# Adjacency two tiles ahead, a later mean, later waits for low key parts, one search pass a row, in a two-step graph kernel

### What is the reference?

```python
h = relu(layernorm(x)); Xf = Xb = Xa = h; Z = 0
S = adj + eye(n)
Rf = S / S.sum(axis=1, keepdims=True).clip(1e-12)
Rb = S / S.sum(axis=0).clip(1e-12)[:, None]
for s in range(2):
    logits = (Xa @ W1) @ W2 @ (Xa @ W3).T
    # per row: keep the largest logits up to a softmax mass of 0.9,
    # softmax again over those that are kept
    A = top_p_softmax(logits, 0.9)
    Xf, Xb, Xa = Rf @ Xf, Rb @ Xb, A @ Xa
    Z = Z + (Xf @ U1[s] + Xb @ U2[s] + Xa @ U3[s])
out = x + layernorm(h + Z) * gamma + beta
```

### Which lines change?

`LEADS[0]` falls from 3 to 2, so one adjacency tile fewer stands in the prologue and the attention of tile 29 in step 0, which had none, now has one beside it; `FIRST_ADJ` spreads the eight pieces of the first tile over the six half tiles of logits. The mean of step 0 is read after both halves of tile 0 are evacuated. Between the steps, the mean goes to another PSUM bank, TensorE makes it after the first value product, and waits for the low parts only there; VectorE sums the keys ahead of the last group's low parts. ScalarE runs one search pass in each of rows 2 to 15.

```diff
@@ -36,7 +36,7 @@
 PER_PART = T // PARTS
 BUFS = 3
 BODY = (T - 5) // BUFS
-LEADS = (3, 1)
+LEADS = (2, 1)
 POINTS = (2, 3)
 AIMS = ((12.0, 14.0), (16.0, 16.0, 16.0, 18.0))
 ROUNDS_OF_8 = (5, 6)
@@ -59,6 +59,7 @@
 PASSES = tuple(1 + 2 * n for n in POINTS)
 SHARE = (0.95, 0.9)
 PASS_AT = ((0, 2, 3, 4, 5), (0, 1, 2, 3, 4, 5, 6))
+FIRST_ADJ = ((0, 1), (2,), (3,), (4,), (5,), (6, 7))
 V_OUT = 6
 INVERT_AT = 1
 V_DVE = T // 2
@@ -91,8 +92,7 @@
             self.wait()
             self.eng.sem_clear(self.sem)
             self.k = 0
-PASS_IN_V = {v: tuple((0, k) for k in (2 * v - 4, 2 * v - 3) if k < PASSES[1]) for v in range(2, 6)}
-PASS_IN_V.update({6 + k: ((1, k),) for k in range(PASSES[1])})
+PASS_IN_V = {2 + u * PASSES[1] + k: (u, k) for u in range(2) for k in range(PASSES[1])}
 
 
 def build(nc, x, adj_t, W1T, W2, W3, U1, U2, U3, gamma, beta, out):
@@ -208,6 +208,7 @@
         tr = ps("tr", [P, 2, BANK])
         acc = ps("acc", [P, BANK])
         sx = ps("sx", [P, BANK])
+        mean_at = (acc[:, 0:D], logits[:, 2, 0:D])
 
         x_loaded = [sem(f"x_loaded{k}") for k in range(2 * PARTS)]
         w_loaded = sem("w_loaded")
@@ -743,7 +744,8 @@
                 if v >= V_DVE:
                     values(v)
                 else:
-                    for u, k in PASS_IN_V.get(v, ()):
+                    if v in PASS_IN_V:
+                        u, k = PASS_IN_V[v]
                         search_pass(1, u, u, k)
             attend(1)
             inverse_std(T - 2)
@@ -785,7 +787,7 @@
             def mean_weights(s):
 
                 pe.wait_ge(key_summed, s + 1)
-                nc.tensor.matmul(acc[:, 0:D], key_sum[:, :], wq_t, start=True, stop=True).then_inc(mean_full, 1)
+                nc.tensor.matmul(mean_at[s], key_sum[:, :], wq_t, start=True, stop=True).then_inc(mean_full, 1)
 
             def logit_rows(s, t, b, nth, half):
 
@@ -878,8 +880,6 @@
                 if v + 1 < T:
                     value_rows(v + 1)
                 pe.wait_ge(v_xt_ready, v + 1)
-                if v == 0:
-                    pe.wait_ge(mean_row_read, 2)
                 for j in range(3):
                     r = 3 * v + j
                     if r >= 2:
@@ -892,6 +892,10 @@
                         ins = nc.tensor.matmul((sx, acc)[r % 2][:, :], xt[:, v % 2, which * P:(which + 1) * P],
                                                u_all[:, j, c, :], start=c == 0, stop=c == DC - 1)
                     ins.then_inc(v_full, 1)
+                    if r == 0:
+                        pe.wait_ge(k_done, 2 * NGROUP)
+                        pe.wait_ge(q_done, 2 * NGROUP)
+                        mean_weights(1)
 
             pe.wait_ge(w_loaded, 16 * 3)
             for c in range(DC):
@@ -912,9 +916,8 @@
                     logit_rows(0, u, u, 1, half)
                     if u == 0 and half:
                         mean_weights(0)
-                    adj_piece(0, 0, 2 * u + half)
-            for k in range(2 * BUFS, NPIECE):
-                adj_piece(0, 0, k)
+                    for k in FIRST_ADJ[2 * u + half]:
+                        adj_piece(0, 0, k)
             for u in range(1, LEADS[0]):
                 for k in range(NPIECE):
                     adj_piece(0, u, k)
@@ -926,13 +929,12 @@
             transpose_group(1, 0)
             for g in range(NGROUP):
                 project(1, g)
-            pe.wait_ge(k_done, 2 * NGROUP)
-            pe.wait_ge(q_done, 2 * NGROUP)
             pe.wait_ge(p_xt_ready, 4 * NGROUP)
-            mean_weights(1)
             value_rows(0)
             for v in range(T):
                 values(v)
+                if v == 0:
+                    pe.wait_ge(mean_row_read, 2)
                 if v < 2 * BUFS:
                     logit_rows(1, v // 2, v // 2, 1, v % 2)
             pe.wait_ge(v_out, V_OUT * V_DVE)
@@ -1020,7 +1022,7 @@
             def read_mean_row(s):
 
                 dve.wait_ge(mean_full, s + 1)
-                v.tensor_copy(mean_row[:, :], acc[:, 0:D]).then_inc(mean_row_read, 1)
+                v.tensor_copy(mean_row[:, :], mean_at[s]).then_inc(mean_row_read, 1)
                 dve.wait_ge(mean_row_read, s + 1)
 
             def mean_of(s, t):
@@ -1116,6 +1118,10 @@
                         if j == 0 and r >= 2:
                             dve.wait_ge(base_stored[r % 2], 16 * (r // 2))
                         if j == 1:
+                            if r == 0:
+                                read_mean_row(1)
+                                for u in (0, 1):
+                                    mean_of(1, u)
                             dve.wait_ge(mean_ready, T + r + 1)
                         if j < 2:
                             v.tensor_scalar(summed, bank[:, 0:D], scale[:, r:r + 1], None, ALU.mult).then_inc(v_out, 1)
@@ -1437,25 +1443,24 @@
 
                 if s:
                     for g in range(NGROUP):
+                        if g + 1 == NGROUP:
+                            sum_keys(1)
                         group_low(1, g)
-                    sum_keys(1)
                     seq(v.memset(window[:, :, SEG:], 0.0))
-                    read_mean_row(1)
-                    for u in (0, 1):
-                        mean_of(1, u)
                 if s == 0:
                     for u in range(BUFS):
                         if u == 1:
                             dve.wait_ge(q_first, 32)
                             dve.wait_ge(q_stored, 32 * (NGROUP - 1))
                         evacuate(u, u, 0)
+                        evacuate(u, u, 1)
                         if u == 0:
                             read_mean_row(0)
                         mean_of(0, u)
-                        evacuate(u, u, 1)
                     read_adj(0)
                     choose(0, 0, lambda: read_adj(1))
-                    read_adj(2)
+                    for u in range(2, LEADS[0]):
+                        read_adj(u)
                 else:
                     for r in range(V_DVE):
                         value_rows(r)
```

### Where does the old version spend its time?

How to read it: one execution, slowest core, us unless ns; L and a number is a source line. 1 busy time by engine, 2 the same in 40 slices (tenths; PEclk the granted TensorE clock), 3 DMA queues, 4 the chain that set the end, 5 groups by cost and what they waited for, 6 DMA issues and landing times.

```text
span 2987.2 us, 40593 instructions
## 1 busy us (share of the span) xinstructions
PE 2921.8 (98%) x11978; PEld 2067.4 (69%) x11978; DVE 2591.3 (87%) x8090; ACT 2217.6 (74%) x3047; POOL 1046.9 (35%) x1519
## 2 busy tenths in 40 slices
PE   6899999999999998999999999999999999999999
PEld 4788888888888886544466666666666666666666
DVE  7798888888888887466399999999999999999996
ACT  5877888887788885484478787878778787878781
POOL 1754544555545440135113232232323232323223
PEclk9999999999999998999999999999999999999999
DMA  4221211111111110100111111111111111111110
GB/s 143 98 67 62 68 65 67 65 65 65 65 66 64 65 63 15 41 22 23 61 47 61 51 61 50 58 53 57 51 57 55 56 59 49 61 52 59 49 57 33
DMA packets 118024, 173.40 MB, mean 58 GB/s; under 512 B 13425, under 2 KB 52145, under 8 KB 117681
## 3 DMA queue, kind: packets, MB, share of 16 engines
q1 hardware_dynamic: 117248, 169.66, 17.2%
q10 hardware_dynamic: 432, 0.15, 0.0%
HBM read 157.17 MB, written 12.58 MB: 57 GB/s over the span
## 4 chain that ended last, share of the span: by engine, by line
PE 94%; ACT 2%; DVE 2%; issue 1%; DMA 0%; POOL 0%; SPq 0%; DVEq 0%; ACTq 0%; POOLq 0%
PE sx L814 44%; PE acc L837 29%; PE tr L826 7%; PE logits L801 4%; PE logits L800 4%; PE sx L892 2%; PE acc L892 2%; ACT dump L640 1%; PE logits L782 1%; PE tr L770 0%; PE tr L873 0%; ACT probs L618 0%; DVE shared L1262 0%; DVE scratch L1257 0%; DVE parts L970 0%
## 5 line engine op out<-in xcount | busy, mean ns | idle before, releaser
L640 ACT ACTIVATE dump<-probs,minus 128x4096 int8<-128x4096 f32 x320 | 1185.0, 3703 | 1.3 <-ACT minus L654 0.7
L837 PE MATMUL acc<-nodes,xt 128*128 128x256 f32 x4096 | 975.7, 380 | 9.8 <-ACT xt L663 9.4
L837 PEld LDWEIGHTS acc<-nodes,xt 128*128 128x128 f32 x4096 | 772.9, 190 | 210.7 <-issue 103.1
L814 PE MATMUL sx<-big,adj_ring 128*128 128x512 f32 x2048 | 915.2, 592 | 1.1 <-issue 0.8
L663 ACT ACTIVATE xt<-tr 128x512 f32<-128x512 f32 x512 | 300.2, 593 | 529.0 <-PE tr L826 493.7
L814 PEld LDWEIGHTS sx<-big,adj_ring 128*128 128x128 f32 x2048 | 372.1, 190 | 387.6 <-issue 387.1
L814 PE MATMUL sx<-nodes,adj_ring 128*128 128x257 f32 x2048 | 483.1, 381 | 9.5 <-DVE rinv L1067 9.5
L446 POOL TENSOR_TENSOR parts<-adj_ring 128x256 f32<-128x256 f32 x256 | 258.7, 1011 | 522.2 <-DMA adj_ring<-adj_t_dram 479.4
L814 PEld LDWEIGHTS sx<-nodes,adj_ring 128*128 128x128 f32 x2048 | 374.5, 191 | 57.2 <-DVE rinv L1067 10.3
L1056 DVE TENSOR_SCALAR_CACHE_REDUCE probs<-logits 128x1024 f32<-128x1024 f32 x256 | 304.7, 1219 | 76.7 <-PE tr L826 67.4
L1262 DVE MAX8 shared<-scratch 128x8 f32<-128x256 f32 x960 | 319.0, 404 | 0.0
(11 more groups left out here) (262 smaller groups left out, 3229.9 us busy)
## 6 DMA issues: line engine op xcount, KB each, us to landing
adj_ring<-adj_t_dram SPq DMA_DIRECT2D x512, 256.0 KB, 2.7
q_tile<-q_dram SPq DMA_DIRECT2D x128, 64.0 KB, 2.4
nodes<-x_in_dram SPq DMA_DIRECT2D x8, 512.0 KB, 8.4
q_dram<-probs SPq DMA_DIRECT2D x32, 128.0 KB, 2.4
base_dram<-parts SPq DMA_DIRECT2D x32, 128.0 KB, 1.7
parts<-base_dram SPq DMA_DIRECT2D x32, 128.0 KB, 2.1
x_in<-x_in_dram SPq DMA_DIRECT2D x31, 128.0 KB, 2.0
out_dram<-x_in SPq DMA_DIRECT2D x31, 128.0 KB, 2.9
```

The costliest lines, as they stand in the source:

```text
L640: act.activation(dump[:, :], probs[:, b, :], func, bias=minus[:, e:e + 1], accum_out=into[:, b, e:e + 1]).then_inc(passes_done, 1)
L814: ins = nc.tensor.matmul(sx[:, 0:width], adj_ring[:, k % RING, c, :], src[:, ch, 0:width], start=ch == 0, stop=ch == T - 1)
L837: ins = nc.tensor.matmul(acc[:, 0:D], xt[:, k % 2, j * P:(j + 1) * P], nodes[:, ch, 0:D], start=ch == 0, stop=ch == T - 1)
```

### How fast was the old version?

| what | value |
|---|---|
| median of 3 runs | 3006.72 us (2989.42 to 3007.0) |
| the profiled execution, its own time and its span | 2989.35 us, 2987.2 us |
| busy, share of the span | TensorE 98%, VectorE 87%, ScalarE 74%, GpSimd 35% |
| chain that ended last | TensorE 94%, ScalarE 2%, VectorE 2% |
| TensorE busy, 90 to 120 us | 21.10 of 30 us |
| TensorE busy, 200 to 1100 us | 900.00 of 900 us |
| TensorE busy, 1140 to 1180 us | 31.55 of 40 us |
| TensorE busy, 1180 to 1220 us | 33.94 of 40 us |
| TensorE busy, 1220 to 1260 us | 36.57 of 40 us |
| TensorE busy, 1260 to 1300 us | 35.56 of 40 us |

### Faster or slower?

New time over old: 0.9951, so close to no change.

| what | before | after |
|---|---|---|
| median of 20 runs each | 2989.46 us (2986.48 to 3007.0) | 2976.35 us (2973.66 to 2995.45) |
| ratio of the runs, 95% interval | | 0.9951 [0.9935, 0.9966] |
| profiled execution, its span | 2989.35 us, 2987.2 us | 2975.73 us, 2973.6 us |

A forecast was written before the change was run, and what follows sets the result against it. TensorE was taken to bound the kernel nearly everywhere, so gains come only where it waits, around the two ends of step 0: 4.9 + 1.5 - 1.5 + 2.4 + 5.9 = 13 us less, predicting 2992 us, range 2970 to 3004 us.

The forecast's parts named there:

- 1.5 us for the mean: Start of step 0: VectorE's 3.94 us wait for the mean before evacuating tile 0's second half shrinks, counted as 1.5 us.
- 2.4 us for the low key parts: Between the steps: the 3.43 us wait for the low key parts goes, about 1 us returns through the mean.
- 5.9 us for the search passes: Between the steps: waits of 1.91 and 2.52 us for ScalarE go, and a restart of 3.46 us becomes 1.98.
- way to not faster: End of step 0: last mask waits for the moved adjacency tile, 6.4 us gain repaid with up to 14, about 3008 us.
- Two tiles ahead: Start of step 0: attention begins at the mask, 115.8 us, not after the third adjacency tile at 120.8 us: 4.9 us earlier.
- The end of step 0: Moved adjacency tile fits TensorE's idle gaps of 5.15 and 4.63 us, but VectorE reads it before its last mask: 1.5 us lost.

### Why was the prediction right, and which of its terms were off?

The forecast was 13 us less, by 4.9 - 1.5 us around attention of step 0, 1.5 us for the mean, 2.4 us for the low key parts and 5.9 us for the search passes. The medians of 20 runs fell by 13.1 us and the traces by 13.6 us. The absolute forecast, 2992 us, stood on a median of three runs (3006.72 us; less the 13 us it would be 2993.7), two of which were near 3007 us; with 20 runs the kernel before is at 2989.46 us, and so the change came to 2976.35 us, near the lower end of the range of 2970 to 3004 us. The 3008 us that the forecast gave for its way to not faster do not follow from its terms: 6.4 us gained and 14 us lost in step 0, and 8.3 us gained between the steps, make 3006.0 us.

The main cause of the gain is the stage between the steps, 10.2 of the 13.6 us between the two traces, where TensorE stood waiting for the other engines:

- Search passes, 5.9 us forecast. With one pass a row as the only change, the stretch from the transposes of value row 2 to those of row 8 took 42.75 us in place of 49.17, and the stage fell by 6.5 us in the trace; the medians fell by 4.5 us (2984.08 against 2988.6). ScalarE makes both the search passes and the copies that TensorE waits for; two passes, 3.70 us each, within one value row, which TensorE does in 7.4 us, held the copies back. The terms were the right ones (waits of 1.91 and 2.52 us, and a slow restart).
- Low key parts, 2.4 us forecast: 3.4 us of wait, less 1 us for the mean between the products. With this part alone, 3.85 us went. What comes back is not the mean, which takes TensorE 0.6 us before and after alike, but a wait of 1.14 us for ScalarE's copy ahead of the first value product. And the forecast left out that the first work behind the old wait ran slowly: the first value product took 3.29 us, and takes 1.98 us once that wait is gone.

In step 0 the forecast of 4.9 us (4.9 + 1.5 - 1.5) was too high; the traces show 3.4 us:

- Two tiles ahead, 4.9 us forecast at the start, less 1.5 us at the end. Attention does start with the mask (the masked logits of the first tile, from VectorE). But the forecast left out that TensorE now stands still for 19.95 us, not 8.90, and that no 15.75 us of adjacency products stand between the standstill and attention to take up the slow clock. The first transposes and adjacency products lost 2.9 us. With TensorE kept busy through the gap by 42 idle products, the clock from 90 to 120 us rose from 0.66 to 1.00, the same products took 1.09 and 3.65 us in place of 1.94 and 5.68, and step 0, counted from its first mask, got 3.8 us shorter. So the low clock behind the longer standstill took the gain, and this term failed. The Trainium skill ("TensorE: Matmul & The Clock Gate", Part 1, "What's actually happening") says that the array runs throttled by default and that activity lifts the throttle; the traces agree, with those durations on either side of the same gap.
- The end of step 0 was to lose 1.5 us to the moved tile; from the first weighted product to the last mask 0.74 us was lost, and 0.45 us more behind it. VectorE's wait for the moved tile was where it was expected, 4.93 us ahead of the last mask, but most of it overlaps with a wait for ScalarE (6.34 us in the trace of before). The fear that up to 14 us would be paid back there did not come true.
- What is left of two tiles ahead, counted from the first mask, is 0.6 us in the profile of after (1094.65 against 1095.25 us to the end of step 0). With the lead as the only change it was 2.5 us by the trace, and the time was 0.9994 [0.9985, 1.0004] of before. Of the 1.9 us between them 1.5 us are work at the low clock at the start: up to the first weighted product it took 7.24 us in the whole change and 5.78 us with the lead alone. Between 0.6 and 2.5 us is as near as the runs come.
- The mean of step 0 read later, 1.5 us forecast: the order alone is worth 2.9 us in the start of the third evacuation (VectorE's copy of the first piece of the second half of tile 0), the second adjacency piece put between the halves takes 1.9 us back, and 1.1 us is left.

So the sum was right by luck in part: of a term of 3.4 us (4.9 - 1.5) only 0.6 us was left in the trace of the whole change and 2.5 us in that of the lead alone, and two others were 0.6 and 1.4 us too small. Of the 3.4 us that step 0 won in the trace, some 1.7 us goes with a clock that happened to be higher from 52 to 58 us in that run (1.00, against 0.72 in the trace of before); step 0 ended 0.4 and 1.9 us earlier in two runs that had not changed it. What the clock did there in the runs without a trace is not known.

### What carries over to other kernels?

Where an engine serves two masters (here ScalarE: search passes, and copies that the bottleneck waits for), spread the long work so that never more than one piece of it stands between two copies: that was the largest part here. Moving work of the bottleneck engine away from a start that waits on others shortens the way to the start, but lengthens the standstill, and the first work behind it can run at the low clock (here 2.9 of 7.45 us were lost so); price both, and look whether what was moved had been covering the gap. Two runs of the same code can differ by the clock in a short prologue (here 0.72 and 1.00 from 52 to 58 us), so compare a part within its own stage, not by the end of the run.

### What did the runs show of the hardware that was not expected?

One run, the whole change with idle products that keep TensorE busy ahead of attention of step 0, was 13 us longer in step 1 than all other traces (1534.8 against 1521.8 us), though its kernel does nothing different there. The idle products are not the reason: seven of the ten runs of that kernel took 2971.30 to 2974.51 us. The lines view of GpSimd from 2100 to 2900 us has one multiply, with its count, busy us, mean ns and the idle us before it, first in the whole change, then in that run.

```profile
L525 POOL TENSOR_TENSOR parts<-parts,gam 128x256 f32<-128x256 f32 x16 | 76.5, 4783 | 1.3
```

```profile
L526 POOL TENSOR_TENSOR parts<-parts,gam 128x256 f32<-128x256 f32 x16 | 11.7, 728 | 1.3
```

The timelines show what lies beside it, in the whole change:

```profile
2143.67 4.78 POOL L525 TENSOR_TENSOR parts<-parts,gam 128x256 f32<-128x256 f32 x1
```

```profile
2143.38 4.49 DVE L1263 SCALAR_TENSOR_TENSOR scratch<-probs,small 128x4096 f32<-128x4096 f32 x1
```

and in the run with the idle products:

```profile
2144.44 0.73 POOL L526 TENSOR_TENSOR parts<-parts,gam 128x256 f32<-128x256 f32 x1
```

```profile
2144.57 0.61 DVE L1200 SCALAR_TENSOR_TENSOR small<-bracket 128x1 f32<-128x1 f32 x1
...
2145.46 0.52 DVE L1203 TENSOR_TENSOR small<-small,bracket 128x1 f32<-128x1 f32 x1
...
2146.02 4.49 DVE L1266 SCALAR_TENSOR_TENSOR scratch<-probs,small 128x4096 f32<-128x4096 f32 x1
```

In the whole change the multiply falls beside VectorE's pass over 4096 columns, which starts 0.29 us before it, and takes 4.78 us. In the other run that pass starts 1.58 us after the multiply, the multiply takes 0.73 us, and VectorE's small operations beside GpSimd take 0.61 and 0.52 us where the same two take 0.20 and 0.16 us at 2142.71 and 2143.19 us in the whole change. The run begins like the others: up to 1948.71 us its multiplies take 4.34 to 4.82 us, and its tiles of step 1 take 48.5 us. From 1997.22 us on the multiplies take 0.73 us, and from 2083.83 us on TensorE waits about half a microsecond for VectorE in 14 of 17 tiles, and a tile takes 49.3 us (2083.83 to 2133.16) in place of 48.5 (2084.04 to 2132.57 in the whole change). These tiles hold nearly all of the 13 us: from 2034.65 us to the last tile's products at 2917.07 us it takes 882.42 us, against 869.77 us in the whole change (2035.52 to 2905.29). The Trainium skill ("SBUF — State Buffer", "SBUF: two separate sides") says that an operation of VectorE with two inputs in SBUF and one of GpSimd that reads SBUF share a pair of ports as an exclusive lock, held for a whole instruction by the one that starts first; both traces agree, 4.78 us on the one side and 0.61 us on the other. That this is where the 13 us come from is read from these two traces and was not tested by itself. Whether the longer times of the other kernels have the same cause was not tested either: this is the only one of them with a trace.
